# Time mix of a hybrid block: four scan inputs kept in PSUM, and TensorE, VectorE and GpSimd in another order

## The chip, the cores and the metric

One core of a Trainium2 chip. The kernel is written with explicit engine programs and semaphores: each engine runs its own list in order. Times are device microseconds of one execution. "before" ran three times: 731.69 in the median (725.08 to 735.86).

## What is computed

The block adds four parts to x (2 sequences of 1024 tokens, 128 channels): a time mix, a feed-forward part with experts, an attention, and the feed-forward part again. Only the time mix is touched. Cut to what matters:

```
xx = shift(x) - x
xw, xk, xv, xr = x + xx * (time_maa + mixed lora)      # four token mixes
r, k, v = xr @ Wr, xk @ Wk, xv @ Wv
w = exp(-exp(time_decay + tanh(xw @ decay_w1) @ decay_w2))  # mean over a head's channels
state = w * state + outer(k, v)                         # per head, 8 x 8 channels
y = r . state(before) + (r . (faaaa * k)) * v
out = layernorm(y) @ Wo
```

The kernel runs the recurrence over time with a scan along the free dimension: for each of the 8 values of m (channel of v in a head), one scan of 512 tokens over 128 partitions, with k * v[m] as the input.

## The kernel before, and how its work is ordered

The 2048 tokens are four chunks c of 512. In each, for m = 0 to 7:

- `spread_rows(c, q)` on TensorE writes v[m], spread over the partitions, to the PSUM banks WIDE[0..3], for four m at a time (q = 0, then q = 1).
- `key_value(c, m)` on VectorE multiplies a_k by WIDE[m % 4] and writes one of four SBUF buffers a_kv (L592).
- `scan(c, m)` on VectorE runs the recurrence with the decay a_d from a_kv to a_state (L598).
- `weigh(c, m)` on GpSimd multiplies a_r by the state of m, to a_g[m % 4] (L511).
- `pick(c, q)` on TensorE sums four a_g into the output bank YB (L275). weigh(c, 4) waits until pick(c, 0) is done, since it writes over a_g[0].

The four WIDE banks serve three users in turn: spread_rows, `mix_out(c + 1)` (the four token mixes of the next chunk, L234) and `project(c + 1, n)` (r, k, v of the next chunk, L254 and L255). While chunk c is scanned, the next chunk is thus prepared: mix_out, `mixed` (VectorE L575, GpSimd L501), `shift_mixed` (ScalarE), `decay_hidden` and `decay_out` (L240, L241, L245), the projections and their copies by ScalarE (L410). Chunk c - 1 is finished in the same iteration: `copy_y`, `turn_y` (transposes, L293), `statistics` (VectorE, L558 to L564), `power` (GpSimd, L488), `shift` (VectorE, L568), `norm_y` (ScalarE, L427), `turn_back` (transposes, L299), `copy_back`, `project_y` (L306), `add_output` (L604). For chunk c + 2, `turn_x` (L218), `copy_x` (ScalarE, L376) and `mix_in` (L227, L228) are done. `diagonal` (L286) and `add_diagonal` (L281) serve the term with faaaa.

What sets the order is the loop over c at the end of each engine's function, written out by hand; the semaphores only hold an instruction back. No scheduler moves anything. An engine waits at the first instruction of its list that can't start, whatever stands behind it.

Of the kernel before, what the change touches and what calls it, by code (L numbers as in the profile page):

```python
# [84 lines left out]
def hybrid_block(nc, w, out):  # L85
    with ExitStack() as ctx:
# [104 lines left out]
        a_d, a_k, a_v, a_r = ([carve(CHUNK) for _ in range(2)] for _ in range(4))  # L191
        a_kv, a_g = [carve(CHUNK) for _ in range(4)], [carve(CHUNK) for _ in range(4)]
        a_state = carve(N_A * (CHUNK + 1)).rearrange("p (m t) -> p m t", m=N_A)
# [17 lines left out]
        def a_pe(pe):  # L211
# [18 lines left out]
            def mix_out(c):  # L230
                pe.wait_ge(s["mix"], c + 1)
                after(pe, s["kv"], N_A * (c - 1) + HALF)
                for f in range(4):
                    i = pe.matmul(WIDE[f][:, :], w2[f * MIX:f * MIX + MIX, :], a_mix[f * MIX:f * MIX + MIX, :],  # L234
                                  start=True, stop=True)
                i.then_inc(s["wf"], 1)
# [10 lines left out]
            def project(c, n):  # L247
                weights = (wv_turned, wrkvo[:, C:2 * C], wrkvo[:, 0:C])[n]
                if n == 1:
                    pe.wait_ge(s["tw"], 2 * c + 2)  # L250
                else:
                    pe.wait_ge(s["tv"], 2 * c + (1 if n == 0 else 2))
                after(pe, s["kv"], N_A * c)
                pe.matmul(WIDE[n][:, :], weights, a_x[c % 2][:, 1:CHUNK + 1], start=True, stop=False)  # L254
                pe.matmul(WIDE[n][:, :], weights, a_t[(2, 1, 3)[n]], start=False, stop=True).then_inc(s["proj"], 1)  # L255

            def spread_rows(c, q):
                if q == 0:
                    pe.wait_ge(s["rkv"], 3 * c + 3)
                elif c + 1 < STEPS:  # L260
                    pe.wait_ge(s["tw"], 2 * c + 4)
                    pe.wait_ge(s["shifted"], 2 * c + 4)
                else:
                    pe.wait_ge(s["kv"], N_A * c + HALF)
                for j in range(HALF):
# [51 lines left out]
            for c in range(-2, STEPS + 1):  # L317
# [16 lines left out]
                if next_:  # L334
                    decay_out(c + 1)
                if now:
                    pick(c, 0)
                if back:
                    turn_back(c - 1)
                if next_:  # L340
                    project(c + 1, 0)
                if back:
                    if c == 1:
                        pe.wait_ge(loaded_turned, TURNED_LOADS * 16)
                    project_y(c - 1)
                if next_:
                    project(c + 1, 1)
                if later_:
                    turn_x(c + 2)
                if next_:  # L350
                    project(c + 1, 2)
                if later_:
                    mix_in(c + 2)
                if now:
                    add_diagonal(c)

        def a_act(act):
# [100 lines left out]
            for c in range(-2, STEPS + 1):  # L458
# [16 lines left out]
                if next_:  # L475
                    projected(c + 1, 0)
                    projected(c + 1, 1)
                if later_:
                    copy_x(c + 2)
                if next_:  # L480
                    projected(c + 1, 2)
                if later_:
                    mix(c + 2)

        def a_pool(pool):
# [40 lines left out]
            for c in range(STEPS + 1):  # L526
                now, next_, later_ = c < STEPS, c + 1 < STEPS, c + 2 < STEPS
                back = 1 <= c
                if now:
                    products(c)  # L530
                    weigh(c, 0)
                    weigh(c, 1)
                if next_:
                    mixed(c + 1, 2)
                    mixed(c + 1, 3)
                if now:
                    weigh(c, 2)
                    weigh(c, 3)
                if back:
                    power(1, c - 1, c)  # L540
                if now:
# [8 lines left out]
        def a_dve(dve):  # L550
# [36 lines left out]
            def key_value(c, m):  # L587
                if m % HALF == 0:
                    dve.wait_ge(s["rkv"], 3 * c + 2)
                    dve.wait_ge(s["rowed"], 2 * c + m // HALF + 1)  # L590
                after(dve, s["state"], N_A * c + m - HALF + 1)
                dve.tensor_tensor(a_kv[m % HALF], a_k[c % 2], WIDE[m % HALF][:, :], ALU.mult).then_inc(s["kv"], 1)  # L592

            def scan(c, m):
                if m == 0:
                    dve.wait_ge(s["d"], c + 1)
                dve.wait_ge(s["kv"], N_A * c + m + 1)
                dve.tensor_tensor_scan(a_state[:, m, 1:CHUNK + 1], a_d[c % 2], a_kv[m % HALF], a_state[:, m, 0:1],  # L598
                                       ALU.mult, ALU.add).then_inc(s["state"], 1)

# [27 lines left out]
            for c in range(STEPS + 1):  # L628
                now, next_, back = c < STEPS, c + 1 < STEPS, 1 <= c
                if now:  # L630
                    first_states(c, 0)
                    for m in range(HALF):
                        key_value(c, m)
                    scan(c, 0)
                    scan(c, 1)
                if next_:
                    mixed(c + 1, 0)
                    mixed(c + 1, 1)
                if c == 1:
                    shift(0, 3, 4)  # L640
                if now:
                    scan(c, 2)
                if back:
                    statistics(1, c - 1)
                if now:
                    scan(c, 3)
                    first_states(c, 1)
                    key_value(c, 4)
                    key_value(c, 5)
                if back:  # L650
                    shift(1, c - 1, c)
                if now:
                    key_value(c, 6)
                    key_value(c, 7)
                    for m in range(HALF, N_A):
# [975 lines left out]
```

## Time and profile before

| | |
|---|---|
| median of three runs | 731.69 us (725.08 to 735.86) |
| the profiled execution | 732.62 us, its span 730.8 us |
| granted TensorE clock over the span | 0.856 |
| busy: TensorE, VectorE, ScalarE, GpSimd | 75%, 65%, 37%, 35% |
| VectorE scans of the time mix (L598) | 32, 53.0 us in total, mean 1700 ns |
| GpSimd products by the state (L511) | 32, 52.3 us in total, mean 1657 ns |

The time mix is the start of the program, until about 167 us; what follows (experts, attention) is not touched. A row of the timeline gives start, duration, engine, line and operation, and in brackets how long the engine had been idle before it and what ended that. The granted clock is a share of TensorE's 2.4 GHz: 0.5 is 1.2 GHz.

### The profile page before, as it was taken

How to read it: one execution, taken by the hardware profiler on the slowest of the kernel's cores; microseconds unless marked ns; L12 is line 12 of the kernel's file. 1: busy time of each engine (PE TensorE's matmuls, PEld its weight loads, DVE VectorE, ACT ScalarE, POOL GpSimd, SP SyncE). 2: the span in 40 equal slices, each digit the busy share in tenths (PEclk: the TensorE clock that was granted, in tenths of full speed). 3: DMA queues.
4: the chain of work that ended last, by engine and by line, in shares of the span. 5: the costliest groups of instructions: out<-in, count | busy, mean ns of one | idle time of the engine just before them, and what ended most of it. 6: DMA issues, size and time to landing. Idle time of an engine off the chain costs nothing.

```text
span 730.8 us, 17660 instructions
## 1 busy us (share of the span) xinstructions
PE 544.7 (75%) x6944; PEld 322.9 (44%) x6944; DVE 473.9 (65%) x827; ACT 267.4 (37%) x565; POOL 254.0 (35%) x239
## 2 busy tenths in 40 slices
PE   0887586444675999119999999999999446758991
PEld 0222232123443334015777677776777334434330
DVE  1358969748762555473678887788878767725552
ACT  3332422120201665024544454444544102016660
POOL 1349668542262366230011112111121122542562
PEclk9999797755588999557999999999999855789996
DMA  5999000000033485300001000010000000243864
GB/s 147 402 348 104 3 1 0 0 0 1 0 122 96 125 232 171 93 9 12 14 17 31 18 18 17 21 28 17 17 18 10 2 0 1 67 149 94 232 196 133
DMA packets 43601, 54.16 MB, mean 74 GB/s; under 512 B 10816, under 2 KB 34176, under 8 KB 42496
## 3 DMA queue, kind: packets, MB, share of 16 engines
q1 hardware_dynamic: 40960, 47.78, 23.4%
q0 software_dynamic: 2560, 5.26, 2.0%
q8 instruction: 56, 0.92, 0.5%
q14 instruction: 25, 0.20, 0.1%
HBM read 43.55 MB, written 9.48 MB: 73 GB/s over the span
## 4 chain that ended last, share of the span: by engine, by line
PE 63%; DVE 18%; issue 7%; POOL 5%; ACT 2%; DMA 2%; SPq 1%; another core or an unknown queue 0%; DVEq 0%; POOLq 0%; ACTq 0%
PE psum L1174 9%; PE psum L772 7%; PE psum L1192 6%; PE psum L1255 5%; PE psum L1229 4%; PE psum L1213 4%; PE psum L788 3%; PE psum L732 3%; PE psum L740 3%; DVE arena L598 2%; PE psum L779 2%; PE psum L254 2%; POOL arena L511 2%; PE psum L1245 2%; PE psum L255 2%
## 5 line engine op out<-in xcount | busy, mean ns | idle before, releaser
L1443 POOL TENSOR_TENSOR arena<-arena 128x1024 f32<-128x1024 f32 x16 | 37.8, 2362 | 218.1 <-DVE arena L1388 218.1
L1017 POOL DMA_INDIRECT y_tok<-arena,to x48 | 54.9, 1144 | 68.8 <-ACT arena L834 62.6
L1174 PE MATMUL psum<-arena 128*128 128x512 f32 x128 | 63.6, 642 | 6.4 <-issue 6.4
L511 POOL TENSOR_TENSOR arena<-arena 128x512 f32<-128x512 f32 x32 | 52.3, 1657 | 29.1 <-DVE arena L598 29.1
L1300 ACT ACTIVATE arena<-psum 128x512 f32<-128x512 f32 x64 | 38.2, 597 | 44.5 <-PE psum L1174 44.5
L598 DVE TENSOR_TENSOR_SCAN arena<-arena 128x512 f32<-128x512 f32 x32 | 53.0, 1700 | 0.0
L772 PE MATMUL psum<-experts,arena 128*32 x96 | 50.0, 602 | 2.0 <-issue 1.2
L772 PE MATMUL psum<-arena 128*32 128x512 f32 x288 | 50.8, 604 | 0.0
L1192 PE MATMUL psum<-arena 128*128 128x128 f32 x384 | 46.7, 278 | 1.3 <-ACT arena L1305 1.0
L1396 DVE TENSOR_TENSOR x_tok<-x_tok,psum 128x512 f32<-128x512 f32 x32 | 22.0, 687 | 38.0 <-PE psum L1255 38.0
L1192 PEld LDWEIGHTS psum<-arena 128*128 128x128 f32 x384 | 45.1, 192 | 1.6 <-ACT arena L1305 1.2
L839 ACT ACTIVATE arena<-experts 128x768 f32 x48 | 40.4, 845 | 14.8 <-issue 14.7
L960 DVE COPY arena<-psum 128x256 f32<-128x256 f32 x48 | 20.3, 424 | 37.0 <-PE psum L779 36.2
L740 PE MATMUL psum<-shared_down,arena 128*128 128x128 f32 x128 | 23.9, 363 | 25.2 <-DVE arena L932 25.2
L1003 POOL DMA_INDIRECT sorted_x<-arena,row x32 | 34.9, 1092 | 20.2 <-DVE row L925 11.0
L1373 DVE TENSOR_REDUCE arena<-psum 128x16 f32<-128x1024 f32 (+1 forms) x32 | 30.6, 958 | 15.9 <-PE psum L1213 15.4
L1255 PEld LDWEIGHTS psum<-arena 128*128 128x128 f32 x256 | 31.4, 200 | 19.6 <-POOL arena L1443 19.6
L1255 PE MATMUL psum<-arena 128*128 128x128 f32 x256 | 34.6, 291 | 6.7 <-POOL arena L1443 6.7
L592 DVE TENSOR_TENSOR arena<-arena,psum 128x512 f32<-128x512 f32 x32 | 20.1, 682 | 29.0 <-PE psum L267 28.8
L1229 PE MATMUL psum<-arena 64*64 64x64 f32 (+2 forms) x1728 | 36.6, 224 | 1.4 <-ACT arena L1315 1.4
L1174 PEld LDWEIGHTS psum<-arena 128*128 128x128 f32 x128 | 21.5, 196 | 36.4 <-ACT arena L1300 19.4
L740 PEld LDWEIGHTS psum<-shared_down,arena 128*128 128x128 f32 x128 | 22.1, 268 | 31.8 <-DVE arena L932 31.8
(198 smaller groups left out, 1226.7 us busy)
## 6 DMA issues: line engine op xcount, KB each, us to landing
arena<-in_experts SPq DMA_DIRECT2D x48, 384.0 KB
experts<-in_experts SPq DMA_DIRECT2D x8, 1536.0 KB, 19.7
arena<-sorted_x SPq DMA_DIRECT2D x48, 64.5 KB
sorted_x<-zeros SPq DMA_DIRECT2D x2, 1536.0 KB, 21.9
arena<-in_w_qkv SPq DMA_DIRECT2D x16, 192.0 KB, 2.6
arena<-y_tok SPq DMA_DIRECT2D x8, 256.0 KB, 3.7
arena<-in_w_out SPq DMA_DIRECT2D x16, 64.0 KB, 1.8
out<-x_tok SPq DMA_DIRECT2D x4, 256.0 KB, 2.8
```

The costliest lines, as they stand in the source:

```text
L511: pool.tensor_tensor(a_g[m % HALF], a_r[c % 2], a_state[:, m, 0:CHUNK], ALU.mult).then_inc(s["g"], 1)
L598: dve.tensor_tensor_scan(a_state[:, m, 1:CHUNK + 1], a_d[c % 2], a_kv[m % HALF], a_state[:, m, 0:1], ALU.mult, ALU.add).then_inc(s["state" ...
L740: mm = pe.matmul(bank[6][:, i * C:i * C + C], f_h[half][:, i * P:i * P + P], shared_down[:, half * C:half * C + C], start=(half == 0), sto ...
L772: mm = pe.matmul(bank[2 + s % 2][rows, :], f_gxt[s % 2][:, rows], weights, start=True, stop=True)
L839: act.activation(f_w_act[s % 5], experts[:, bass.ds(at, WROW)], ACT.Copy).then_inc(t["w_act"], 1)
L1017: pool.indirect_dma_start(out=y_tok, out_offset=bass.IndirectOffsetOnAxis(ap=f_to[:, s:s + 1], axis=0), in_=f_gy[s % 4], in_offset=None).t ...
L1174: pe.matmul(ring("in", n, j)[:, :], b_w[n % 2][:, which * P:which * P + P], x, start=True, stop=True)\
L1192: mm = pe.matmul(ring("in", n, 5 + i // 4)[:, i % 4 * P:i % 4 * P + P], x, b_w[n % 2][:, 2 * P:3 * P], start=True, stop=True)
L1229: pe.matmul(place(Y[r][out]), b_v[n % 2][rows, i, out], e[rows, head, i - part.start, cols], start=(i == 0), stop=last_place(r, i, cols))
L1255: mm = pe.matmul(ring("out", n, i // 4)[:, i % 4 * C:i % 4 * C + C], b_yn[:, i * P:i * P + P], b_wo[n % 2], start=True, stop=True)
L1300: act.activation((b_q, b_k)[which][:, part * CHUNK:part * CHUNK + CHUNK], src, ACT.Copy, scale=(D_B ** -0.5, 1.0)[which]).then_inc(h["drai ...
L1443: pool.tensor_tensor(b_yn, b_y, b_rec, ALU.mult).then_inc(h["normed"], 1)
```

## The change

- The four a_kv buffers are gone. The first four products of a chunk are written back into their own PSUM bank WIDE[m], and scans 0 to 3 read them there. The other four are written into the place of the state, and scans 4 to 7 run in place in SBUF.
- mix_out(c + 1), which writes WIDE, now waits for four scans of chunk c instead of four products. project(c + 1, n) waits for product 4 + n alone instead of all eight, and spread_rows(c + 1, 0) waits for all eight.
- VectorE: all four scans stand directly behind the four products; statistics and mixed behind them; then four products, shift, four scans.
- TensorE: the three projections stand together, behind decay_out and turn_back; pick(c, 0), add_diagonal, project_y, turn_x and mix_in follow.
- GpSimd: weigh 0 to 3 in a row, then power, then the mixes and the diagonal. ScalarE: copies of the projections together.

```diff
-        a_kv, a_g = [carve(CHUNK) for _ in range(4)], [carve(CHUNK) for _ in range(4)]
+        a_g = [carve(CHUNK) for _ in range(4)]
...
-                after(pe, s["kv"], N_A * (c - 1) + HALF)
+                after(pe, s["state"], N_A * (c - 1) + HALF if c else 0)
                 for f in range(4):
                     i = pe.matmul(WIDE[f][:, :], w2[f * MIX:f * MIX + MIX, :], a_mix[f * MIX:f * MIX + MIX, :],
...
-                after(pe, s["kv"], N_A * c)
+                after(pe, s["kv"], N_A * (c - 1) + HALF + n + 1 if c else 0)
                 pe.matmul(WIDE[n][:, :], weights, a_x[c % 2][:, 1:CHUNK + 1], start=True, stop=False)
...
                 if q == 0:
                     pe.wait_ge(s["rkv"], 3 * c + 3)
+                    after(pe, s["kv"], N_A * c)
                 elif c + 1 < STEPS:
                     pe.wait_ge(s["tw"], 2 * c + 4)
                     pe.wait_ge(s["shifted"], 2 * c + 4)
                 else:
-                    pe.wait_ge(s["kv"], N_A * c + HALF)
+                    pe.wait_ge(s["state"], N_A * c + HALF)
...
                 if next_:
                     decay_out(c + 1)
-                if now:
-                    pick(c, 0)
                 if back:
                     turn_back(c - 1)
                 if next_:
-                    project(c + 1, 0)
+                    for n in range(3):
+                        project(c + 1, n)
+                if now:
+                    pick(c, 0)
+                    add_diagonal(c)
                 if back:
                     if c == 1:
                         pe.wait_ge(loaded_turned, TURNED_LOADS * 16)
                     project_y(c - 1)
-                if next_:
-                    project(c + 1, 1)
                 if later_:
                     turn_x(c + 2)
-                if next_:
-                    project(c + 1, 2)
-                if later_:
                     mix_in(c + 2)
-                if now:
-                    add_diagonal(c)
...
                 if now:
                     products(c)
-                    weigh(c, 0)
-                    weigh(c, 1)
+                    for m in range(HALF):
+                        weigh(c, m)
+                if back:
+                    power(1, c - 1, c)
                 if next_:
                     mixed(c + 1, 2)
                     mixed(c + 1, 3)
-                if now:
-                    weigh(c, 2)
-                    weigh(c, 3)
-                if back:
-                    power(1, c - 1, c)
...
-                after(dve, s["state"], N_A * c + m - HALF + 1)
-                dve.tensor_tensor(a_kv[m % HALF], a_k[c % 2], WIDE[m % HALF][:, :], ALU.mult).then_inc(s["kv"], 1)
+                product = WIDE[m] if m < HALF else a_state[:, m, 1:CHUNK + 1]
+                dve.tensor_tensor(product, a_k[c % 2], WIDE[m % HALF][:, :], ALU.mult).then_inc(s["kv"], 1)
...
-                dve.tensor_tensor_scan(a_state[:, m, 1:CHUNK + 1], a_d[c % 2], a_kv[m % HALF], a_state[:, m, 0:1],
-                                       ALU.mult, ALU.add).then_inc(s["state"], 1)
+                states = a_state[:, m, 1:CHUNK + 1]
+                product = WIDE[m] if m < HALF else states
+                dve.tensor_tensor_scan(states, a_d[c % 2], product, a_state[:, m, 0:1], ALU.mult, ALU.add).then_inc(s["state"], 1)
...
                     for m in range(HALF):
                         key_value(c, m)
-                    scan(c, 0)
-                    scan(c, 1)
+                    for m in range(HALF):
+                        scan(c, m)
+                if c == 1:
+                    shift(0, 3, 4)
+                if back:
+                    statistics(1, c - 1)
                 if next_:
                     mixed(c + 1, 0)
                     mixed(c + 1, 1)
...
                 if now:
-                    scan(c, 2)
-                if back:
-                    statistics(1, c - 1)
-                if now:
-                    scan(c, 3)
                     first_states(c, 1)
-                    key_value(c, 4)
-                    key_value(c, 5)
+                    for m in range(HALF, N_A):
+                        key_value(c, m)
                 if back:
                     shift(1, c - 1, c)
```

On TensorE, in chunk 1, from the second spread_rows (L267) on, the code before has: decay_out (L245), pick(1, 0) (L275), turn_back (L299), project 0 (L254, L255), project_y (L306), project 1, turn_x (L218), project 2.

```order
L267 MATMUL psum<-arena 128x512 x4
L245 MATMUL psum<-arena 128x512
L275 MATMUL psum<-arena 32x512 x4
L299 MATMUL psum<-const,arena 128x128 x4
L254 MATMUL psum<-arena 128x512
L255 MATMUL psum<-arena 128x512
L306 MATMUL psum<-arena 128x128 x4
L254 MATMUL psum<-arena 128x512
L255 MATMUL psum<-arena 128x512
L218 MATMUL psum<-const,arena 128x128 x4
L254 MATMUL psum<-arena 128x512
L255 MATMUL psum<-arena 128x512
```

The changed code has at the same place of TensorE's list (L268 is spread_rows, L276 pick, L282 add_diagonal, L300 turn_back, L307 project_y):

```order
L268 MATMUL psum<-arena 128x512 x4
L245 MATMUL psum<-arena 128x512
L300 MATMUL psum<-const,arena 128x128 x4
L254 MATMUL psum<-arena 128x512
L255 MATMUL psum<-arena 128x512
L254 MATMUL psum<-arena 128x512
L255 MATMUL psum<-arena 128x512
L254 MATMUL psum<-arena 128x512
L255 MATMUL psum<-arena 128x512
L276 MATMUL psum<-arena 32x512 x4
L282 MATMUL psum<-arena,const 128x512
L307 MATMUL psum<-arena 128x128 x4
```

The pick moved from in front of the transposes to behind the projections, and the projections stand together; turn_x and mix_in (not shown) follow project_y.

On VectorE, in chunk 2, the code before has, from the first products (L592) to the last (the scan, L598, is called SCALAR_TENSOR_TENSOR here):

```order
L592 TENSOR_TENSOR arena<-arena,psum 128x512 x4
L598 SCALAR_TENSOR_TENSOR arena<-arena 128x512 x2
L575 SCALAR_TENSOR_TENSOR arena<-psum,vectors,arena 128x512 x2
L598 SCALAR_TENSOR_TENSOR arena<-arena 128x512
L558 BN_STATS arena<-psum 128x6 x4
L561 BN_AGGR arena<-arena 128x2 x4
L564 TENSOR_SCALAR arena<-arena 128x4
L598 SCALAR_TENSOR_TENSOR arena<-arena 128x512
L582 MEMSET arena 128x4
L592 TENSOR_TENSOR arena<-arena,psum 128x512 x2
L568 SCALAR_TENSOR_TENSOR arena<-arena 128x4
L592 TENSOR_TENSOR arena<-arena,psum 128x512 x2
```

The changed code has at the same place of VectorE's list (L582 is the product, L590 the scan, L565 mixed, L558 shift):

```order
L582 TENSOR_TENSOR psum<-arena,psum 128x512 x4
L590 SCALAR_TENSOR_TENSOR arena<-arena,psum 128x512 x4
L548 BN_STATS arena<-psum 128x6 x4
L551 BN_AGGR arena<-arena 128x2 x4
L554 TENSOR_SCALAR arena<-arena 128x4
L565 SCALAR_TENSOR_TENSOR arena<-psum,vectors,arena 128x512 x2
L572 MEMSET arena 128x4
L582 TENSOR_TENSOR arena<-arena,psum 128x512 x4
L558 SCALAR_TENSOR_TENSOR arena<-arena 128x4
```

The four scans that stood around the mixing and the statistics now stand in front of both, and between mixed and the second products no scan is left.

## Rows read from the trace of the kernel before

**Rows 1.** Timeline of VectorE: start us, us, engine, line, operation, [idle before, releaser]
```profile
45.64 2.48 DVE L592 TENSOR_TENSOR arena<-arena,psum 128x512 f32<-128x512 f32 x4 [15.19 <-PE psum L267]
48.04 2.45 DVE L598 TENSOR_TENSOR_SCAN arena<-arena 128x512 f32<-128x512 f32 x2
...
71.60 2.48 DVE L592 TENSOR_TENSOR arena<-arena,psum 128x512 f32<-128x512 f32 x4 [2.91 <-PE psum L267]
...
76.37 1.38 DVE L575 SCALAR_TENSOR_TENSOR arena<-psum,vectors,arena 128x512 f32<-128x512 f32 x2
...
102.65 2.48 DVE L592 TENSOR_TENSOR arena<-arena,psum 128x512 f32<-128x512 f32 x4 [6.63 <-PE psum L267]
...
131.32 2.48 DVE L592 TENSOR_TENSOR arena<-arena,psum 128x512 f32<-128x512 f32 x4 [4.07 <-PE psum L267]
...
158.07 0.89 DVE L558 BATCH_NORM_STATS2 arena<-psum 128x6 f32<-128x128 f32 x4 [4.80 <-PE psum L293]
...
159.42 0.17 DVE L564 TENSOR_SCALAR arena<-arena 128x4 f32<-128x4 f32 x1
...
166.56 0.69 DVE L604 TENSOR_TENSOR x_tok<-x_tok,psum 128x512 f32<-128x512 f32 x1 [5.69 <-PE psum L306]
```

**Rows 2.** Chain of waits, 71 to 103 us: start us, us, engine, line
```profile
89.35 1.11 PE psum L299 x4
90.46 1.71 PE psum L254 x2
...
93.88 1.02 PE psum L306 x8
94.90 0.86 PE psum L254 x2
...
100.49 0.86 PE psum L281 x2
101.35 1.12 PE psum L267 x8
```

**Rows 3.** Stretches: length, busy us by engine (instructions), granted clock, DMA
```profile
72.40:80.00 7.60, 5.44 (x26) 1.81 (x26) 7.60 (x9) 3.84 (x8) 4.65 (x4) 1.00 0.28 12
85.50:93.70 8.20, 6.29 (x17) 2.49 (x18) 7.24 (x8) 2.28 (x5) 5.71 (x5) 0.50 0.00 1
93.70:103.00 9.30, 9.30 (x43) 4.37 (x41) 2.67 (x4) 2.97 (x6) 6.15 (x5) 0.98 0.00 0
```

**Rows 4.** Single lines: count, duration ns least/median/most, first and last start
```profile
L598 DVE TENSOR_TENSOR_SCAN arena<-arena x32: 1251/1616/2367, 48.0 to 150.6; 128x512 f32<-128x512 f32 x32
L511 POOL TENSOR_TENSOR arena<-arena x32: 1083/2002/2177, 49.4 to 153.5; 128x512 f32<-128x512 f32 x32
L592 DVE TENSOR_TENSOR arena<-arena,psum x32: 674/682/691, 45.6 to 145.5; 128x512 f32<-128x512 f32 x32
L912 DVE TENSOR_TENSOR_SCAN arena<-const,psum x2: 1219/1220/1221, 194.6 to 618.1; 128x512 f32<-128x512 f32 x2
```

**Rows 5.** Timeline of TensorE, columns as in rows 1
```profile
48.27 1.14 PE L234 MATMUL psum<-arena 32*128 32x512 f32 x8 [2.80 <-DVE arena L592]
...
55.04 1.12 PE L245 MATMUL psum<-arena 64*128 64x512 f32 x2
...
74.23 1.14 PE L234 MATMUL psum<-arena 32*128 32x512 f32 x8 [1.87 <-DVE arena L592]
...
85.59 1.94 PE L275 MATMUL psum<-arena 128*32 128x512 f32 x8 [3.66 <-POOL arena L511]
...
102.35 1.06 PE L275 MATMUL psum<-arena 128*32 128x512 f32 x8
...
154.84 1.38 PE L275 MATMUL psum<-arena 128*32 128x512 f32 x8 [2.56 <-POOL arena L511]
```

**Rows 6.** Timeline of ScalarE, columns as in rows 1
```profile
87.79 1.50 ACT L427 ACTIVATE arena<-psum,arena 128x128 f32<-128x128 f32 x4 [4.47 <-DVE arena L568]
...
97.24 0.59 ACT L376 ACTIVATE arena<-psum 128x512 f32<-128x512 f32 x1
```

More of the change, by code:

```diff
@@ L475, in a_act @@
                 if next_:
-                    projected(c + 1, 0)
-                    projected(c + 1, 1)
+                    for n in range(3):
+                        projected(c + 1, n)
                 if later_:
                     copy_x(c + 2)
-                if next_:
-                    projected(c + 1, 2)
-                if later_:
                     mix(c + 2)
@@ L638, in a_dve @@
                     mixed(c + 1, 1)
-                if c == 1:
-                    shift(0, 3, 4)
                 if now:
-                    scan(c, 2)
-                if back:
-                    statistics(1, c - 1)
-                if now:
-                    scan(c, 3)
                     first_states(c, 1)
-                    key_value(c, 4)
-                    key_value(c, 5)
+                    for m in range(HALF, N_A):
+                        key_value(c, m)
                 if back:
@@ L652, in a_dve @@
                 if now:
-                    key_value(c, 6)
-                    key_value(c, 7)
                     for m in range(HALF, N_A):
```

## The prediction

> **What bounds the kernel now.** I read the starts of the first product on VectorE first, because they cut the stage into four intervals: 45.64, 71.60, 102.65 and 131.32, and the last residual add ends at 166.56 + 0.69 = 167.25 [rows 1]. So the intervals are 25.96, 31.05, 28.67 and 35.93 us, 121.6 us of the span. In these rows the reader is to see that VectorE is not the limit: before each first product it sits idle (2.91, 6.63 and 4.07 us), and it is TensorE's row spreading (L267) that releases it. The chain of waits from 89 us on then shows what TensorE does in that time: transposes back, project 0, output projection, project 1, turn_x, project 2, mix_in, add_diagonal, spread_rows, one after another [rows 2]. The clock by stretch shows why the first of them is slow: 0.50 from 85.5 to 93.7, 0.98 after that, that is 1.2 and then nearly 2.4 GHz [rows 3]. A projection costs four matrix passes, 2 x 1.71 us at the low clock and 2 x 0.86 at the high one [rows 2]. So the time of an interval is how late the transposes back (turn_back) may start, plus TensorE's queue behind them.
>
> **What the change takes out.** Three things. The second products of a chunk no longer wait for a scan to free one of four buffers; they are made at places where the scan is long done, so I charge no gain. The projections of the next chunk no longer wait for pick, which waited for GpSimd's products. And four scans of eight have one stream in PSUM. What a scan costs today depends on GpSimd: 1251 ns at best, 1616 in the median, 2367 at worst, and a GpSimd product 1083 at best and 2002 in the median [rows 4]: the two alternate when both have two streams in SBUF. The product that reads one stream from PSUM stays within 674 to 691 [rows 4], though GpSimd is busy beside many of them. No row shows a scan with a PSUM stream beside a GpSimd operation; alone it takes 1219 to 1221 (L912) [rows 4]. The bounds of the four scans are so 1.2 us each (as alone) and about 2.1 (as alternating, the pace of GpSimd's 2002 to 2177); I take 1.2, since the product is the nearest row with one stream in each memory. The Trainium skill, "SBUF — State Buffer", section Who interferes with whom, says that a VectorE instruction with two SBUF inputs takes turns with GpSimd and one with a single SBUF input does not. By that rule the four scans stay at 1.2; these traces agree for the product and leave the scan open.
>
> Another rule speaks against the change. The row says 1.22 for a scan with a PSUM stream and 1.25 for the fastest one without [rows 4], so I charge nothing. "VectorE: DVE Perf Modes" of the Trainium skill, section on the errata, gives a fixed part of 120 cycles for a PSUM source and 58 for an SBUF one; an estimate from that is 62 cycles or 0.065 us a scan, +1.0 us over sixteen, which would make the sum below 737 in place of 736.
>
> The four products written into PSUM have no row at all. Below: 0.67, the least of the product's own row [rows 4], saves nothing. Above: if reading and writing one bank cost two passes, twice 0.68, that is 1.36. I take 0.68, as TensorE's and ScalarE's use of the bank is kept apart by semaphores.
>
> **What it moves, and the sum.** In the code before, scans 2 and 3 lay over mix_out, the mixing, decay_hidden and spread_rows. Now the banks are occupied until scan 3 has read the last, so mix_out stands behind all four scans, and what followed it is uncovered.
>
> From first product to the end of scan 3: four products 2.40 (45.64 to 48.04), four scans, two of them 2.45 and two more 2 x 1.19 [rows 1], together 7.23. mix_out follows 0.15 later (the products end at 48.12, it starts at 48.27) [rows 1, 5], at 7.38.
>
> Chunk 0. TensorE waited over 7 us, so mix_out to decay_out run as they did after a wait of 2.80: from 48.27 to 55.04 + 1.12 = 56.16, 7.89 us [rows 5], to 15.27. The fifth product, which project 0 waits for, is read just before that (spread_rows ends at 14.2, 0.25 to VectorE, 0.68). Three projections follow at the high clock, as the work before them is unbroken: 6 x 0.86 = 5.16 [rows 2], 20.4; pick(0,0) 1.0 [rows 5], add_diagonal 0.9, turn_x 0.5 (half of the 1.11 that four transposes take at the low clock), copy_x on ScalarE with its handover 0.7 [rows 6] (before, a projection lay over it), mix_in two pairs, 1.7, and spread_rows to the first product 1.3 (101.35 to 102.65) [rows 1, 2]. 26.5 in place of 25.96: **+0.6**.
>
> Chunk 1. mix_out at 7.38, turn_y behind it in TensorE's order, after mix_out's 1.1 and itself 1.1 at the low clock, since TensorE has now waited over 6 us where it waited 1.87 [rows 2, 5]: 9.6. Only then can VectorE take the statistics: 158.07 to 159.42 + 0.17 = 1.52 [rows 1], 11.1; the first mixing 0.7 [rows 1], 11.9; decay_hidden two pairs, 1.8, and spread_rows 1.2 [rows 2], the fifth product at 15.2. Four products 2.4, the shift 0.2, 17.8; norm_y 1.5 [rows 6], transposes back at 19.4 (before 17.75). TensorE has then stood idle for over 3 us since decay_out, so it starts at the low clock as before: to the end of project 0 takes 89.35 to 93.88, less the overlap 4.4 [rows 2], 23.8. Projects 1 and 2 3.4, pick 1.0, add_diagonal 0.9, project_y 1.0, turn_x 0.5, copy_x with the extra column 0.8, mix_in 1.7, spread_rows 1.3 make 34.4 in place of 31.05: **+3.4**. Against before, about 1.6 of it is the late turning, 1.0 pick, which used to lie in front of the transposes, and 0.8 the uncovered copy.
>
> Chunk 2 has no turn_x, copy_x and mix_in: 34.4 - 3.0 = 31.4 in place of 28.67: **+2.7**.
>
> Chunk 3. No mix_out is left, spread_rows follows scan 3 (7.23 + 0.15 + 1.1 + 0.25 = 8.7), the statistics fill that wait, the fifth product starts at 8.9, the shift ends at 11.5, norm_y 13.1, the transposes 14.2. pick(3,0) 1.94 at the low clock [rows 5], 16.1. weigh 4 to 7 wait for it, as they overwrite what it reads, and then run beside no scan: 4 x 1.15 (at best 1.08 [rows 4]) = 4.6, 20.8. The last pick starts there, before it was at 154.84 - 131.32 = 23.5 [rows 1, 5]. The rest of the tail, 12.4 us of handovers to 167.25, stays, or gains up to 0.8 if TensorE, less long idle, has the higher clock; I take 0.3 of it: **-3.0**.
>
> Sum: 0.6 + 3.4 + 2.7 - 3.0 = +3.7 us. In chunks 0 to 2 too weigh 4 to 7 wait for pick(c,0), which ends at about 21 and 28 us, and they end 4.7 later. In chunks 0 and 1 that is before spread_rows of the next chunk ends (26.3, 34.2), so the second pick behind it doesn't wait; in chunk 2 it is 1.7 us after, and TensorE's pick, diagonal and turn_y of chunk 3 come later by that, under the four scans, which last until 7.23. So I charge nothing; without that cover it would be 1.7. The profiled execution took 732.62 with a span of 730.8; 732.6 + 3.7 = 736.3. It lies 0.9 above the median of the runs shown, 731.69, so against that it is 735.4. I say 736.
>
> **The rivals.**
> - The clock holds through the waits: 4.4 becomes 2.3 in chunks 1 and 2, and turning and the diagonal gain about 0.5 in each. -5 us, 731 to 732: no change. For it: behind a wait of 1.87 us the clock stood at 1.00 (72.4 to 80) [rows 3, 5]. Against: behind a wait of 3.66 the clock was 0.50 for 8 us [rows 3, 5], and the waits here are 3.4 and over 6.
> - GpSimd stalls the PSUM scans after all (the change does not free them): scans 2 and 3 of each chunk take 2.1, 4 x 2 x 0.95 = +7.6, 744.
> - Products into PSUM at two passes: 16 x 0.68 = +10.9, all in front of mix_out, 747. **This one ends slower**: 2% of 732.6 is 14.7, so it decides from +10.8, that is 1.36 us a product; just short of it the result is still within 2%. For it: no row with a PSUM write by VectorE; against: nothing in the rows slows one that reads there.
> - TensorE never reaches the high clock in the new order: each later pair of passes costs 0.86 more, some 8 us in each of chunks 0 to 2, 758. Against: before, 4.4 us of work after a wait brought it up each time [rows 2, 3].
> - A gain over 2% would need 14.7 us of the 121.6; the scans gain nothing where TensorE's queue ends last, and only the tail, 3.0 us, is set by what the change shortens. I see no mechanism for it.
>
> **How the numbers follow.** Forecast (+1 to +7) 0.68; clock holds 0.15; GpSimd stalls 0.07; double writes 0.06; low clock 0.03; a gain 0.01. The range reaches down to the clock case with the scatter of the runs (725.08 to 735.86 before), 728, and up to the stall case, 745; that leaves out the last three and some scatter. 2% is about what a measurement of this kernel can tell from no change. Slower takes the low clock and half of the double writes, 0.06; faster 0.01; the rest 0.93.
>
> **What would show it.** Product rows at 0.68 and the four scans at 1.2 with GpSimd's products beside them near 1.1; VectorE idle some 2 us behind scan 3 until turn_y's transposes, and again until spread_rows; first products 26.5, 34.4 and 31.4 apart; the last pick 20.8 behind the last first product. It is wrong if VectorE's statistics come before mix_out ends, if the clock is up in the first projection of chunks 1 and 2, or if weigh 4 to 7 end after the next spread_rows.

## The result and the profile after

The changed kernel takes 741.67 us in the median of ten runs, the kernel before 731.07 in ten. The ratio is 1.0146 with an interval of 1.0095 to 1.0197: slower, by less than 2%. (Ratios are made from undisturbed runs, so they need not be the ratio of the medians.) The profiled execution has a span of 740.2 us, 9.4 longer than before.

I cut the stage as before, by the first product of each chunk. VectorE's timeline of the changed kernel, with L582 the products, L590 the scans, L548 the statistics, L595 the residual add:

```profile
43.34 2.49 DVE L582 TENSOR_TENSOR psum<-arena,psum 128x512 f32<-128x512 f32 x4 [12.82 <-PE psum L268]
45.73 4.79 DVE L590 TENSOR_TENSOR_SCAN arena<-arena,psum 128x512 f32<-128x512 f32 x4
...
71.27 2.49 DVE L582 TENSOR_TENSOR psum<-arena,psum 128x512 f32<-128x512 f32 x4 [3.86 <-PE psum L268]
...
81.77 0.89 DVE L548 BATCH_NORM_STATS2 arena<-psum 128x6 f32<-128x128 f32 x4 [3.27 <-PE psum L294]
...
87.20 2.48 DVE L582 TENSOR_TENSOR arena<-arena,psum 128x512 f32<-128x512 f32 x4 [1.56 <-PE psum L268]
...
107.44 2.49 DVE L582 TENSOR_TENSOR psum<-arena,psum 128x512 f32<-128x512 f32 x4 [3.70 <-PE psum L268]
...
140.03 2.49 DVE L582 TENSOR_TENSOR psum<-arena,psum 128x512 f32<-128x512 f32 x4
...
172.42 0.69 DVE L595 TENSOR_TENSOR x_tok<-x_tok,psum 128x512 f32<-128x512 f32 x1 [5.69 <-PE psum L307]
```

The differences of these starts, with those of [rows 1] beside them, in us:

| interval | before | forecast | after |
|---|---|---|---|
| chunk 0 (43.34 to 71.27) | 25.96 | 26.5 | 27.93 |
| chunk 1 (to 107.44) | 31.05 | 34.4 | 36.17 |
| chunk 2 (to 140.03) | 28.67 | 31.4 | 32.59 |
| chunk 3 and the tail (to 173.11) | 35.93 | 32.9 | 33.08 |
| the stage | 121.6 | 125.3 | 129.8 |

So the stage is 8.2 us longer. The other 1.2 of the 9.4 lie outside it: the first product comes 2.3 us earlier (43.34 against 45.64), and what follows the last residual add takes 567.1 us where it took 563.5. The part behind varies from trace to trace without cause in the code. The part ahead does too, and that hides a loss of 1.1 us which is the change's ("Both kernels once more").

The single operations did what was asked. Count, then least, median and most in ns, for the first products and first scans, the in-place scans and GpSimd's products:

```profile
L582 DVE TENSOR_TENSOR psum<-arena,psum x16: 689/690/697, 43.3 to 141.8; 128x512 f32<-128x512 f32 x16
L590 DVE TENSOR_TENSOR_SCAN arena<-arena,psum x16: 1252/1253/1273, 45.7 to 146.0; 128x512 f32<-128x512 f32 x16
L590 DVE TENSOR_TENSOR_SCAN arena<-arena x16: 1254/1258/1278, 61.0 to 155.6; 128x512 f32<-128x512 f32 x16
L504 POOL TENSOR_TENSOR arena<-arena x32: 1087/1176/1270, 47.1 to 160.1; 128x512 f32<-128x512 f32 x32
```

Against [rows 4] the alternating is gone: no scan takes over 1278 ns where 2367 was the most, and GpSimd's median falls from 2002 to 1176. A product that reads and writes its own PSUM bank costs 690 in place of 682. VectorE is busy 455 us in place of 474, GpSimd 235 in place of 254, and the kernel is slower: neither was the limit. TensorE's timeline shows the limit (L234 mix_out, L294 turn_y, L287 diagonal, L300 turn_back, L254 and L255 the projections, L276 pick):

```profile
50.67 2.09 PE L234 MATMUL psum<-arena 32*128 32x512 f32 x8 [7.50 <-DVE arena L590]
...
78.60 2.09 PE L234 MATMUL psum<-arena 32*128 32x512 f32 x8 [6.50 <-DVE arena L590]
80.62 1.11 PE L294 MATMUL psum<-const,arena 128*128 128x128 f32 x4
81.52 1.91 PE L287 MATMUL psum<-arena 128*128 128x512 f32 x2
...
91.34 1.12 PE L300 MATMUL psum<-const,arena 128*128 128x128 f32 x4 [3.26 <-ACT arena L423]
92.25 1.92 PE L254 MATMUL psum<-arena 128*128 128x512 f32 x2
93.96 1.91 PE L255 MATMUL psum<-arena 128*128 128x512 f32 x2
95.67 1.81 PE L254 MATMUL psum<-arena 128*128 128x512 f32 x2
97.31 1.02 PE L255 MATMUL psum<-arena 128*128 128x512 f32 x2
...
99.98 1.07 PE L276 MATMUL psum<-arena 128*32 128x512 f32 x8
```

Two waits to read here: 6.50 us in front of mix_out (7.50 in chunk 0), ended by a scan, and 3.26 in front of turn_back, ended by ScalarE's norm_y. Behind each, TensorE is slow. The clock by stretch (length, busy us and count of each engine, granted clock, DMA) says by how much:

```profile
78.60:84.00 5.40, 4.84 (x14) 1.76 (x14) 2.16 (x11) 1.79 (x4) 1.84 (x2) 0.54 0.00 0
91.30:97.30 6.00, 5.96 (x10) 2.94 (x11) 3.18 (x3) 1.38 (x2) 0.00 (x0) 0.50 0.00 0
97.30:107.40 10.10, 9.32 (x45) 3.98 (x47) 0.70 (x2) 2.49 (x5) 6.17 (x6) 1.00 0.00 1
```

0.50 is the lower level, 1.2 GHz, 1.00 the upper, 2.4 GHz.

### The profile page after: what moved, and what is told of

Read it like the earlier page. It is cut to its first block, busy times and chain, and to the rows that moved or that the text cites. A ratio compares the mean times of both kernels' runs of the same rounds, so it can differ in the third digit from the quotient of the medians.

```text
span 740.2 us, 17656 instructions
## 1 busy us (share of the span) xinstructions
PE 544.2 (74%) x6944; PEld 323.7 (44%) x6944; DVE 455.1 (61%) x827; ACT 267.6 (36%) x565; POOL 234.9 (32%) x239
## 4 chain that ended last, share of the span: by engine, by line
PE 64%; DVE 20%; issue 6%; ACT 3%; POOL 2%; DMA 2%; another core or an unknown queue 1%; SPq 1%; DVEq 0%; POOLq 0%; ACTq 0%
PE psum L1160 8%; PE psum L758 7%; PE psum L1178 6%; PE psum L1241 5%; PE psum L1215 4%; PE psum L1199 4%; PE psum L774 3%; DVE arena L590 2%; PE psum L765 2%; PE psum L726 2%; PE psum L1231 2%; PE psum L254 2%; PE psum L1223 2%; PE psum L718 2%; PE psum L255 2%
## 5 line engine op out<-in xcount | busy, mean ns | idle before, releaser
L504 POOL TENSOR_TENSOR arena<-arena 128x512 f32<-128x512 f32 x32 | 37.0, 1177 | 51.0 <-PE psum L276 34.3
L1178 PE MATMUL psum<-arena 128*128 128x128 f32 x384 | 46.7, 278 | 1.3 <-ACT arena L1291 1.0
L1178 PEld LDWEIGHTS psum<-arena 128*128 128x128 f32 x384 | 45.1, 192 | 1.6 <-ACT arena L1291 1.2
L825 ACT ACTIVATE arena<-experts 128x768 f32 x48 | 40.4, 846 | 14.5 <-issue 14.4
L1241 PEld LDWEIGHTS psum<-arena 128*128 128x128 f32 x256 | 32.9, 208 | 19.6 <-POOL arena L1429 19.6
L1241 PE MATMUL psum<-arena 128*128 128x128 f32 x256 | 36.1, 299 | 6.4 <-POOL arena L1429 6.4
L1160 PEld LDWEIGHTS psum<-arena 128*128 128x128 f32 x128 | 21.5, 197 | 36.4 <-ACT arena L1286 19.4
L1215 PEld LDWEIGHTS psum<-arena 64*64 64x64 f32 x1728 | 33.3, 139 | 5.8 <-ACT arena L1301 1.5
L1311 ACT ACTIVATE arena<-psum 128x1024 f32<-128x1024 f32 x16 | 16.4, 1024 | 53.5 <-PE psum L1231 53.5
```

Source lines behind the costliest of these rows:

```text
L504: pool.tensor_tensor(a_g[m % HALF], a_r[c % 2], a_state[:, m, 0:CHUNK], ALU.mult).then_inc(s["g"], 1)
L825: act.activation(f_w_act[s % 5], experts[:, bass.ds(at, WROW)], ACT.Copy).then_inc(t["w_act"], 1)
L1160: pe.matmul(ring("in", n, j)[:, :], b_w[n % 2][:, which * P:which * P + P], x, start=True, stop=True)\
L1178: mm = pe.matmul(ring("in", n, 5 + i // 4)[:, i % 4 * P:i % 4 * P + P], x, b_w[n % 2][:, 2 * P:3 * P], start=True, stop=True)
L1215: pe.matmul(place(Y[r][out]), b_v[n % 2][rows, i, out], e[rows, head, i - part.start, cols], start=(i == 0), stop=last_place(r, i, cols))
L1241: mm = pe.matmul(ring("out", n, i // 4)[:, i % 4 * C:i % 4 * C + C], b_yn[:, i * P:i * P + P], b_wo[n % 2], start=True, stop=True)
```

## The experiments

The theories. A: the order is what costs; TensorE's queue behind turn_back and VectorE's wait behind the four scans set the interval. C: the long waits of the new order leave TensorE at the low clock just where its work is waited for. B, the rival: holding the PSUM banks through the scans is what costs, whatever the order. The measure is the stage, worked out in each trace as in the table above.

### Pick in front again

```diff
                     decay_out(c + 1)
+                if now:
+                    pick(c, 0)
+                    add_diagonal(c)
                 if back:
                     turn_back(c - 1)
...
-                if now:
-                    pick(c, 0)
-                    add_diagonal(c)
```

> The changed kernel with one thing undone on TensorE: pick(c, 0) and add_diagonal(c) stand in front of turn_back and the projections again. Theory A (TensorE's queue behind turn_back sets the end): both lie in the 3.26 us that TensorE waits for turn_back, so 1.0 + 0.96 us leave the chain in chunks 1 and 2, -4 us against the changed kernel, intervals 2 and 3 near 34.2 and 30.6; the last interval stays near 33, since weigh 4 to 7, no longer held by pick, run beside scans 4 to 7 and both take 2.1. Theory C (clock): the work in the wait also keeps TensorE's clock up, project 0 takes 1.7 in place of 3.4, then -8 to -9. Theory B (the occupied banks alone): no change.

Measured: ratio to before 0.9979 (0.9938 to 1.0021), the whole loss is gone. Intervals 26.61, 31.23, 28.37, 33.66, a stage of 119.9, 9.9 under the changed kernel. TensorE's timeline in chunk 1:

```profile
83.59 1.06 PE L276 MATMUL psum<-arena 128*32 128x512 f32 x8
84.59 1.12 PE L282 MATMUL psum<-arena,const 128*128 128x512 f32 x2
86.92 0.66 PE L300 MATMUL psum<-const,arena 128*128 128x128 f32 x4 [1.21 <-ACT arena L423]
87.42 1.02 PE L254 MATMUL psum<-arena 128*128 128x512 f32 x2
```

pick and add_diagonal fill the wait, 1.21 us of it remain, and behind it the transposes take 0.66 in place of 1.12 and each pair of project 0 1.02 in place of 1.92. The fifth product is where it was in chunk 1 (15.9 us behind the first), so all of that chunk's 4.9 us come from TensorE's queue: 2.0 of pick and add_diagonal, 2.9 of clock. That is A and C together, the second of the three expectations. Not all of the 9.9 is the order's: in chunk 0 the fifth product, which depends on nothing that was moved, comes 14.1 us behind the first in place of 15.3. There the clock rose earlier behind the same wait of 7.50 (decay_hidden's first pair, L240, takes 1.07 in place of 1.84). Without these 1.2 us the gain is 8.7, within the 8 to 9 expected. B is not needed: the banks are held as long as in the changed kernel, and the loss is gone.

### Turning in front of mix_out

```diff
-                if next_:
-                    mix_out(c + 1)
                 if back:
                     turn_y(c - 1)
                 if now:
                     diagonal(c)
+                if next_:
+                    mix_out(c + 1)
```

> The changed kernel with turn_y(c - 1) and diagonal(c) in front of mix_out(c + 1) on TensorE, where neither waits for a scan. Theory A: the statistics stand directly behind scan 3 (7.3 us after the first product, not 10.5), the fifth product at about 14 in place of 15.9 in chunks 1 and 2 and 13.3 in place of 15.3 in chunk 0; -5 to -6 us against the changed kernel. Rival (mix_out at the low clock and decay_hidden set the pace, what stands before them costs nothing): -1 or less.

Measured: ratio 1.0147 (1.0082 to 1.0213), that of the changed kernel; the stage 127.65, 2.1 us shorter, between the 5 to 6 of theory A and the 1 or less of the rival. Chunk 0 even grew, from 27.93 to 28.85. The statistics do start at 7.2 us behind the first product, in place of 10.5. But:

```profile
79.52 1.77 PE L234 MATMUL psum<-arena 32*128 32x512 f32 x8 [3.59 <-DVE arena L590]
82.14 1.97 PE L240 MATMUL psum<-arena 128*64 128x512 f32 x2 [0.85 <-DVE arena L565]
83.90 1.91 PE L241 MATMUL psum<-arena 128*64 128x512 f32 x2
```

With turn_y and diagonal gone from behind mix_out, decay_hidden (L240, L241) is the first work after the wait, and now that runs at the low clock, 1.97 and 1.91 where it was 1.07 and 1.02. Most of what the order gave, the clock took back. Theory A had left that out; the rival had named these two steps.

### All products in SBUF

```diff
-                product = WIDE[m] if m < HALF else a_state[:, m, 1:CHUNK + 1]
+                product = a_state[:, m, 1:CHUNK + 1]
...
-                product = WIDE[m] if m < HALF else states
+                product = states
...
-                after(pe, s["state"], N_A * (c - 1) + HALF if c else 0)
+                after(pe, s["kv"], N_A * (c - 1) + HALF if c else 0)
```

(and the last spread_rows waits for four products likewise.)

> The changed kernel, its order kept, but products 0 to 3 too go to the place of the state in SBUF and scans 0 to 3 run in place there; mix_out waits for the four products, not for the scans. Theory B (PSUM held by the products is what costs): mix_out comes 4.8 us earlier and the chain behind it too, -12 to -14 us in chunks 0 to 2, faster than before the change. Theory A (VectorE's order: four scans ahead of the mixing): mixed still stands behind scan 3, scans 2 and 3 take 2.1 again beside GpSimd and end 2 us later, the fifth product at about 15.2 in chunks 1 and 2, 13.1 in chunk 0 and 2 later in chunk 3: -2 us, within 2 either way.

Measured: ratio 1.0291 (1.0235 to 1.0346), a stage of 135.55, 5.8 us longer than with PSUM. B falls for this order: mix_out does come 2.6 us behind the first product, and nothing is won. VectorE, then TensorE, in chunk 1:

```profile
76.58 6.56 DVE L590 TENSOR_TENSOR_SCAN arena<-arena 128x512 f32<-128x512 f32 x4
...
91.78 2.48 DVE L582 TENSOR_TENSOR arena<-arena,psum 128x512 f32<-128x512 f32 x4 [3.97 <-PE psum L268]
```

```profile
76.81 1.14 PE L234 MATMUL psum<-arena 32*128 32x512 f32 x8 [1.80 <-DVE arena L582]
...
86.22 1.97 PE L240 MATMUL psum<-arena 128*64 128x512 f32 x2 [6.82 <-DVE arena L565]
87.98 1.91 PE L241 MATMUL psum<-arena 128*64 128x512 f32 x2
```

Four scans take 6.56 in place of 4.79, since two of them alternate with GpSimd again, the mixing stands behind them, and the wait has only moved: 6.82 us in front of decay_hidden, which then runs at the low clock. I had expected it within 2 of the changed kernel; it is A with C on top. So PSUM, in this order, pays 5.8 us; the order costs more than that, as this stage, without any product in PSUM, is 13.9 us longer than that of the kernel before.

### The waits filled

```diff
                 pe.wait_ge(s["mix"], c + 1)
+                for _ in range(7 if c else 0):
+                    pe.matmul(MISC[:, :], wrkvo[:, 0:C], a_x[c % 2][:, 1:CHUNK + 1], start=True, stop=True)
                 after(pe, s["state"], N_A * (c - 1) + HALF if c else 0)
...
+                if back and now:
+                    pe.wait_ge(s["diag"], c + 1)
+                    for _ in range(4):
+                        pe.matmul(OB[:, :], wrkvo[:, 0:C], a_x[c % 2][:, 1:CHUNK + 1], start=True, stop=True)
                 if back:
                     turn_back(c - 1)
```

> The changed kernel with matmuls whose result nobody reads, in TensorE's waits alone: seven in front of mix_out's wait for the scans, into the bank of the mixing, and four in front of turn_back, into the bank of the diagonal. Theory C (the clock falls in the long waits and that is what the forecast missed): mix_out 1.1 in place of 2.0, turn_y and diagonal at half, project 0 1.7 in place of 3.4, about -9 us against the changed kernel, granted clock over 0.9 in chunks 0 to 2. Rival (the low clock is hidden behind waits for VectorE and ScalarE): 0 to -3, with the clock up.

Measured: ratio 0.9978 (0.9933 to 1.0022), a stage of 119.8, 10.0 us under the changed kernel, with nothing moved. TensorE in chunk 1 (L233 and L342 are the filling, seven and four matmuls that the trace counts as 14 and 8 instructions; L236 mix_out, L296 turn_y, L302 turn_back, L256 project 0):

```profile
71.51 6.28 PE L233 MATMUL psum<-arena 128*128 128x512 f32 x14
77.99 1.14 PE L236 MATMUL psum<-arena 32*128 32x512 f32 x8 [0.20 <-DVE arena L596]
79.07 0.66 PE L296 MATMUL psum<-const,arena 128*128 128x128 f32 x4
...
86.01 3.70 PE L342 MATMUL psum<-arena 128*128 128x512 f32 x8
89.55 0.60 PE L302 MATMUL psum<-const,arena 128*128 128x128 f32 x4
89.98 1.02 PE L256 MATMUL psum<-arena 128*128 128x512 f32 x2
```

mix_out 1.14 in place of 2.09, turn_y 0.66 in place of 1.11, project 0 at 1.02 a pair. From 60 to 130 us the granted clock is 1.00, where the changed kernel has 0.81. C holds as expected. "TensorE: Matmul & The Clock Gate" of the Trainium skill, section HAM oscillation, tells of a loop whose waits let the array fall back to the half clock each time. The rows of the changed kernel agree (0.50 behind its waits), and these add that the work that keeps the clock up need not be wanted by anybody.

### Orders and filling together

Both orders at once (pick in front, turning in front of mix_out):

> The changed kernel with both orders of TensorE: pick(c, 0) and add_diagonal(c) in front of turn_back, and turn_y and diagonal in front of mix_out. The first alone gave a stage (first product to last residual add) of 119.9 us, the second alone 127.65, the changed kernel 129.8. If the two gains add: 117.7. If the second pays for its earlier start with a low clock in decay_hidden, as it did alone (3.6 in place of 1.9 in chunk 1), and that stays: 118 to 120, no gain over the first.

Measured: ratio 1.0016 (0.9975 to 1.0056), a stage of 119.8. The second order adds nothing to the first, as the second expectation had it: decay_hidden lasts from 10.3 to 14.0 us behind the first product.

Pick in front, and seven unread matmuls in front of mix_out's wait:

> pick(c, 0) and add_diagonal(c) in front of turn_back, and seven matmuls nobody reads in front of mix_out's wait for the scans. Theory C (the low clock behind mix_out's wait is on the chain): mix_out 1.07 in place of 2.0, turn_y and diagonal at half, the fifth product at 12.5 in chunk 0 and 14.4 in chunks 1 and 2, in place of 14.1 and 15.9; a stage of 115 to 116, 4 to 5 us under the order alone. Rival (the clock there is already hidden once pick stands in front): 119 to 120.

Measured: ratio 0.9958 (0.9918 to 0.9999), a stage of 115.3, intervals 25.02, 29.73, 26.87, 33.67. As expected, 4.6 us under the order alone.

All three, with five unread matmuls:

> All three: both orders of TensorE and five matmuls nobody reads in front of mix_out's wait. Order and clock together: statistics directly behind scan 3, decay_hidden at the high clock, fifth product near 12.3 in all of chunks 0 to 2, a stage of 110 to 113, some 2% of the time under the kernel before. If ScalarE's norm_y, which stands behind decay, or the power takes the place of the late fifth product, only 115.

Measured: ratio 0.9891 (0.983 to 0.9951), a stage of 114.2, short of the 110 to 113: chunks 1 and 2 take 27.87 and 24.94, but chunk 0 27.72, as five are too few for its longer wait: 2.06 us of it are left, and mix_out takes 2.09. With eight there:

```diff
-                for _ in range(5 if c else 0):
+                for _ in range((0, 8, 5, 5)[c]):
```

> As e7_orders_fill, but eight of the unread matmuls in front of mix_out(1), where five left a wait in which the clock fell (mix_out 2.0 and decay_hidden 3.7 in chunk 0). Clock: the first interval 24.5 to 25 in place of 27.7, the stage about 111.5. If the first interval is bound by something else: 27.7 again.

Measured: ratio 0.9815 (0.9755 to 0.9876), a stage of 111.45. Chunk 0 falls to 25.43, less than hoped, since mix_out, behind the eight, starts 0.5 us after the scan has ended; its mix_out and decay_hidden are at the high clock:

```profile
41.36 7.03 PE L233 MATMUL psum<-arena 128*128 128x512 f32 x16
48.32 1.14 PE L236 MATMUL psum<-arena 32*128 32x512 f32 x8
50.34 1.07 PE L242 MATMUL psum<-arena 128*64 128x512 f32 x2 [0.87 <-DVE arena L567]
```

This is the fastest version, 1.2 to 2.5% under the kernel before by its interval: 10.1 us less stage than before, 18.3 less than the change.

### The filling in the kernel before

The question is whether the filled waits help only the new order. Four unread matmuls in front of pick(c, 0) and two between pick and turn_back, nothing else:

```diff
                 if now:
+                    pe.wait_ge(s["diag"], c + 1)
+                    for _ in range(4):
+                        pe.matmul(OB[:, :], wrkvo[:, 0:C], a_x[c % 2][:, 1:CHUNK + 1], start=True, stop=True)
                     pick(c, 0)
+                if back and now:
+                    for _ in range(2):
+                        pe.matmul(OB[:, :], wrkvo[:, 0:C], a_x[c % 2][:, 1:CHUNK + 1], start=True, stop=True)
```

> The kernel before, order unchanged, with four matmuls nobody reads in front of pick(c, 0) and two between pick and turn_back, in TensorE's waits. Clock: turn_back and project 0 at the high clock, 4.4 becomes 2.3 in chunks 1 and 2, project 0 of chunk 0 too, a stage of 114 to 116 in place of 121.6. If the gain of the filled waits belongs to the changed order alone: 121 to 122.

Measured: ratio 0.9965 (0.9927 to 1.0003), a stage of 117.8, between the two expectations: chunks 1 and 2 gain 2.3 and 2.2 (28.79 and 26.49), as expected. Chunk 0 gains nothing (26.03): its project 0 is faster, but its mix_out and what follows are slower, at the low clock behind the same wait of 2.80 that left mix_out at 1.14 before:

```profile
42.19 2.09 PE L234 MATMUL psum<-arena 32*128 32x512 f32 x8 [2.80 <-DVE arena L598]
```

The last interval is 0.6 longer (36.51), as turn_back there stands, without a wait, behind two unread matmuls that take 3.57 us. So filled waits gave 3.8 us of the stage here, and 10.0 in the changed kernel.

### Both kernels once more

> The changed kernel as it is, a second profile. If its intervals are set by order: 27.9, 36.2, 32.6, 33.1 again within 0.5. If the clock's rise within them is a matter of when, single intervals differ by 1 to 2, and the part behind the stage, which no change touches (563.5 before, 567.1 after), differs by several us too.

> The kernel before as it is, a second profile, for the same question: a stage of 121.6 within 1 if order sets it; the part behind it anywhere between 563 and 573, as in the traces so far.

Measured: the changed kernel 28.04, 36.23, 32.64, 33.09, a stage of 130.0; the kernel before 25.95, 31.10, 28.69, 35.91, 121.7. Each stands within 0.3 of its first trace, so the 8.2 us of the stage are the change's. Behind the stage the same kernels took 564.2 and 566.4 where they had taken 567.1 and 563.5: there the sign turns round, that part is scatter.

Ahead of the stage the second trace shows what the first one hid. The kernel before and the second trace of the changed one keep the same pace until project 1 (its L255); first the kernel before, then the changed one:

```profile
39.51 1.02 PE L255 MATMUL psum<-arena 128*128 128x512 f32 x2
...
42.53 1.02 PE L227 MATMUL psum<-arena 128*128 128x512 f32 x2
```

```profile
39.52 1.02 PE L255 MATMUL psum<-arena 128*128 128x512 f32 x2
...
43.53 1.12 PE L227 MATMUL psum<-arena 128*128 128x512 f32 x2 [0.83 <-ACT arena L372]
```

The first product follows at 45.64 and 46.75. The new order holds here as well: turn_x stands behind all three projections, nothing lies over copy_x (L372 now), and mix_in (L227) waits 0.83 for it. So 1.1 us more are the change's, 9.3 with the stage. In its first trace the changed kernel came to that L255 3.4 us earlier (36.11), which hid them.

## Why the prediction was right, and where it was not

The forecast was no change within 2%, 736 us in a range of 728 to 745; measured are 741.67, a loss of 1.5%. The direction and the range held, but the band that was given the most chance, +1 to +7 us, did not: the stage alone lost 8.2. Of the 5.7 us between 736 and 741.67, 4.5 are in the stage, and 1.1 lie ahead of it, where the sum charged nothing; that the two fill the difference so well is partly luck, as the ratio's interval is over 7 us wide. By its steps:

- **The single operations**: products into PSUM at 0.68 (measured 0.690), first scans at 1.2 and not stalled by GpSimd (1.253 at 4.79 for four): right. The rivals on both fall: no double writes, no stall. The rule of the Trainium skill in "SBUF — State Buffer", Who interferes with whom, which the prediction could check only for the product, is now borne out for the scan: 1252 to 1273 with one stream in PSUM beside GpSimd's products at 1087 to 1270, and 2223 at most in the experiment with all streams in SBUF. The estimate from "VectorE: DVE Perf Modes" of the Trainium skill, section on the errata, 0.065 us more for a scan from PSUM, does not show: 1253 against 1258 in place.
- **The place of the loss**: mix_out behind the four scans, turn_y behind mix_out, the statistics behind turn_y. Right: VectorE waits 3.27 us for L294. First product to the end of scan 3 was forecast at 7.23 and is 7.2, turn_back in chunk 1 at 19.4 and is 20.1.
- **mix_out's 1.1 us is the term that was mis-sized.** The prediction took it from [rows 5] after waits of 2.80 and 1.87 and charged the low clock only to what stands behind it, though the waits were now over 6 us. It takes 2.0 to the next start (78.60 to 80.62; 50.67 to 52.69), 0.9 to 0.95 more in each of chunks 0 to 2, 2.8 us in all. That is the larger part of the 4.5 between the stage's forecast and its measure (125.3 and 129.8).
- **Project 1 in chunk 1** was put at the high clock, 1.7; it takes 2.5 (95.67 to 98.18), as the clock came up in its middle: 0.8 more. The remaining 0.9 is in tenths, mix_in 1.9 in place of 1.7 among them.
- **The part ahead of the first product** was not in the sum. The copy that the new order uncovers was priced at 0.7 in chunk 0 and 0.8 in chunk 1; it is uncovered there too, for 1.1.
- **The tail**, -3.0: measured -2.85. The number is right partly by luck: the last pick came at 21.4 in place of 20.8, and what follows it took 11.7 in place of 12.1.
- **weigh 4 to 7 behind pick**: right, they end 0.4 and 1.4 us ahead of TensorE's next pick in chunks 0 and 1, and in chunk 2 TensorE waits 1.79 for them (its pick at 141.24), hidden under the scans as was said. The last sign of being wrong (that they end after the next spread_rows) contradicts this: it came true in chunk 2, as the sum itself had it.
- **The rival "the clock holds through the waits"** had a chance of 0.15 and did not happen; the filled waits show its price was set too low, 10 us and not 5, since mix_out and project 1 were missing in it. What the prediction did not see is that both losses can be taken back on TensorE alone.
- **The rival of double writes** rests on a slip: 14.7 less 3.7 is 11.0 and not 10.8, so its +10.9 would have stayed just short of 2%. Nothing hangs on it, as a product took 0.690.

Not settled: how the loss divides between order and clock, as the two are not additive. Pick in front gains 9.9, filled waits 10.0, both 14.5 (with the filling at mix_out alone). What the new orders of GpSimd and ScalarE are worth by themselves is not shown either: no run takes them back.

## What to carry to other kernels

Look at what an engine does first after each wait, not only at the wait. Here mix_out took 2.09 us behind waits of 6.50 and 7.50, and 1.14 behind 2.80 in the kernel before, but 2.09 behind the same 2.80 in that kernel with the filling. So a row's duration may only be carried over with the wait in front of it, and where both levels have been seen, both belong in the range. Put work that is ready into the wait in front of the chain's next step rather than behind it (pick and add_diagonal: 2 us of work in a chunk moved, 8.7 us of the stage gained). Where no such work is there, matmuls that nobody reads, into a bank that is free, kept the clock up; count them to end just before the wait does.

## What the runs showed that was not expected

TensorE's pace depends on more than the program. The same instructions of the changed kernel, ahead of its first product (L245 decay_out, L254 and L255 project 0), in its first trace and then in its second:

```profile
32.38 1.12 PE L245 MATMUL psum<-arena 64*128 64x512 f32 x2 [0.68 <-ACT arena L388]
33.43 1.12 PE L254 MATMUL psum<-arena 128*128 128x512 f32 x2
...
36.11 1.02 PE L255 MATMUL psum<-arena 128*128 128x512 f32 x2
```

```profile
32.32 2.07 PE L245 MATMUL psum<-arena 64*128 64x512 f32 x2 [0.68 <-ACT arena L388]
34.32 2.07 PE L254 MATMUL psum<-arena 128*128 128x512 f32 x2
...
39.52 1.02 PE L255 MATMUL psum<-arena 128*128 128x512 f32 x2
```

They start within 0.06 us of each other, and four pairs take 3.73 us (32.38 to 36.11) in one and 7.20 (32.32 to 39.52) in the other; from there on both go at the same pace. So the first product comes at 43.3 in one and at 46.75 in the other. The granted clock of the stretch seems not to show it: of 34 to 36 us both traces have it at 1.00.

```profile
34.00:36.00 2.00, 2.00 (x6) 0.91 (x5) 0.00 (x0) 1.41 (x3) 0.00 (x0) 1.00 0.98 418
```

```profile
34.00:36.00 2.00, 2.00 (x3) 0.83 (x3) 0.00 (x0) 1.32 (x2) 0.00 (x0) 1.00 1.06 455
```

The first is the first trace with six matmuls, the second the second trace with three. But a view shows 1.00 also where the trace holds no record of the clock. The first record, with 1.00, starts at 32.4 us in the first trace and at 39.4 in the second (39.4 too in that of the kernel before), and these are the moments at which the pairs turn fast. So the half pace ahead of it, which is that of the stretch at 0.50 in the stage, is the lower clock, and a 1.00 early in a span has to be checked against the durations. The DMA load, nearly full in both, does not set the two apart. Over all traces of this study the first product lies between 39.6 and 47.1, and the part behind the stage, in which no kernel differs, takes between 562.2 and 572.6. That is as large as the changes looked for, so a single span tells little here. The stage of each of the two kernels repeats within 0.3 in its two traces; that the clock's rise can still move one chunk by about 1 us is seen in chunk 0 of the first experiment.
